# Batch statistics of the late key/value groups: from matmuls over squares to BatchNorm passes over row tiles

## What was changed

The statistics of the late groups are no longer made from the transposed x. A new input holds the late rows with rows on partitions. The sync queue brings it in as 256 tiles of 128 x 512 float32 through four buffers, and VectorE takes one BatchNorm statistics pass over each and gathers eight of them into the mean and variance of 128 rows. ScalarE and VectorE work on four columns of those, 1024 numbers of a group go to HBM, and one load spreads them into the key workspace. The passes of a group are at every second tick for the first group and at every third for the others, up to a window ahead of the group's matmuls. The key and value matmuls start later (tick 52, not 12), at one for each 1.6 and 1.5 ticks, with 112 ticks to a group. Between the last key matmul, VectorE's keys and the first value matmul lie ticks 50, 53 and 56 of a group (before: 72, 72 and 77).

```diff
-WINDOW = 117
-WINDOW_0 = 12
-SQUARES_AT = {1 + 4 * part: part for part in range(8)}
-STAT_AT = {6 + 4 * part: part for part in range(8)}
-STAT_COPY_AT, VARIANCE_AT = 35, 46
-KEY_AT = {41 + c: c for c in range(NCHUNK)}
-INVERSE_AT, SCALED_MEAN_AT, KEYS_AT = 51, 56, 72
-VALUE_AT = {77 + c: c for c in range(NCHUNK)}
-VALUES_AT, TRANSPOSES_AT, VALUE_COPY_AT = 108, 113, 114
+WINDOW = 112
+WINDOW_0 = 52
+def stats_tick(g, i):
+    return 14 + 2 * i if g == NEARLY else 80 + 96 * (g - NEARLY - 1) + 3 * i
+STATS_AT = {stats_tick(g, i): (g, i) for g in range(NEARLY, NGROUP) for i in range(32)}
+GATHER_AT = {stats_tick(g, 8 * n + 7) + 1: (g, n) for g in range(NEARLY, NGROUP) for n in range(4)}
+INVERSE_AT = {stats_tick(g, 31) + 2: g for g in range(NEARLY, NGROUP)}
+SCALED_MEAN_AT = {stats_tick(g, 31) + 4: g for g in range(NEARLY, NGROUP)}
+KEY_AT = {1 + 8 * c // 5: c for c in range(NCHUNK)}
+KEYS_AT = 53
+VALUE_AT = {56 + 3 * c // 2: c for c in range(NCHUNK)}
+VALUES_AT, TRANSPOSES_AT, VALUE_COPY_AT = 104, 107, 108
...
-                def stat_part(g, part, xs):          # TensorE
-                    t.wait_ge(d_sq, 8 * (g - NEARLY) + part + 1)
...
-                        t.matmul(st[32 * h:32 * h + 32, :], ones[:, 0:32], x,
-                                 start=(c < 2), stop=(c >= 30))
-                        ins = t.matmul(st[64 + 32 * h:96 + 32 * h, :], ones[:, 0:32],
-                                       sq[:, (c % 4) * 512:(c % 4 + 1) * 512],
-                                       start=(c < 2), stop=(c >= 30))
...
-                def squares(g, part, xs):            # VectorE
-                    x = xs[:, (part % 2) * 2048:(part % 2 + 1) * 2048]
-                    v.tensor_tensor(sq, x, x, OP.mult).then_inc(d_sq, 1)
+                def late_stats(g, i):
+                    k = 32 * (g - NEARLY) + i
+                    v.wait_ge(c_tm[k % NTM], 16 * (k // NTM + 1))
+                    if k == 0:
+                        v.wait_ge(d_ag, 8)
+                    elif i % 8 == 0:
+                        v.wait_ge(d_ga, k // 8)
+                    v.bn_stats(stats[:, (i % 8) * 6:(i % 8 + 1) * 6], xtm[k % NTM]).then_inc(d_bs, 1)
+
+                def gather_stats(g, tile):
+                    n = 4 * (g - NEARLY) + tile
+                    v.wait_ge(d_bs, 8 * n + 8)
+                    if g > NEARLY:
+                        v.wait_ge(d_mr, g)
+                    v.bn_aggr(mvk[:, 2 * tile:2 * tile + 2], stats[:]).then_inc(d_ga, 1)
...
+                def spread_stats(k):                 # GpSimd's queue
+                    g.wait_ge(c_row, 16 * (k + 1))
+                    g.wait_ge(d_v, NEARLY + k)
+                    g.dma_start(kBC, stscr[k % 2:k % 2 + 1, :].partition_broadcast(128)).then_inc(c_st, 16)
...
+                s.wait_ge(p_q, 64)                   # the sync queue
+                for n in range(32 * (NGROUP - NEARLY)):
+                    if n >= NTM:
+                        s.wait_ge(d_bs, n - NTM + 1)
+                    s.dma_start(xtm[n % NTM], xrow[n // 8][:, (n % 8) * 512:(n % 8 + 1) * 512]).then_inc(
+                        c_tm[n % NTM], 16)
+                    if n >= 32 and n % 32 == 5:
+                        store_stats(n // 32 - 1)
+                store_stats(NGROUP - NEARLY - 1)
```

More of the change, by code:

```diff
@@ L27 @@
 NX = 5
+NTM = 4
 NA = 10
@@ L206, in build_nc @@
     xown = nc.dram_tensor("xown", [1024, D], F32, kind="ExternalInput").ap()
+    xrow = nc.dram_tensor("xrow", [32, 128, D], F32, kind="ExternalInput").ap()
     xt = nc.dram_tensor("xt", [NGROUP, 128, NCHUNK * 512], F32, kind="ExternalInput").ap()
@@ L218, in build_nc @@
     out_d = nc.dram_tensor("out", [32, 128, 1024], F32, kind="ExternalOutput").ap()
-    stscr = nc.dram_tensor("stscr", [2, 2048], F32).ap()
+    stscr = nc.dram_tensor("stscr", [2, 1024], F32).ap()
     held = contextlib.ExitStack()
@@ L242, in build_nc @@
         mvo = left(held, "mvo", [128, 16], F32)
+        mvk = left(held, "mvk", [128, 8], F32)
+        st8 = left(held, "st8", [128, 8], F32)
         negmuo = left(held, "negmuo", [128, 8], F32)
@@ L302, in build_nc @@
         xl = [xnT[:, i * 4096:(i + 1) * 4096] for i in range(NL)]
-        sq = xnT[:, 20480:22528]
-        stat4 = xnT[:, 20480:24576].bitcast(F32).rearrange("p (k h n) -> p k h n", k=2, h=2)
+        xtm = [xnT[:, 20480 + i * 1024:21504 + i * 1024].bitcast(F32) for i in range(NTM)]
         bbf = qr[:, 32768:36864]
@@ L391, in build_nc @@
             c_xl = [sem(f"c_xl{i}") for i in range(NL)]
-            d_sq, p_sq, p_eq, p_vq = sem("d_sq"), sem("p_sq"), sem("p_eq"), sem("p_vq")
+            p_eq, p_vq = sem("p_eq"), sem("p_vq")
+            c_tm = [sem(f"c_tm{i}") for i in range(NTM)]
+            d_bs, d_ga = sem("d_bs"), sem("d_ga")
             a_sqf, d_as, d_ax, c_mask = (sem(n) for n in ("a_sqf", "d_as", "d_ax", "c_mask"))
-            d_ms, c_row, c_st = sem("d_ms"), sem("c_row"), sem("c_st")
-            p_st, a_st, p_mu, a_mu, p_ex = (sem(n) for n in ("p_st", "a_st", "p_mu", "a_mu", "p_ex"))
+            c_row, c_st = sem("c_row"), sem("c_st")
+            p_mu, a_mu, p_ex = (sem(n) for n in ("p_mu", "a_mu", "p_ex"))
             d_mm, d_var, a_lnk, a_rsk, d_mr = (sem(n) for n in ("d_mm", "d_var", "a_lnk", "a_rsk", "d_mr"))
@@ L451, in weight_sums @@
                     ins.then_inc(p_S, 1)
-                def stat_part(g, part, xs):
-                    t.wait_ge(d_sq, 8 * (g - NEARLY) + part + 1)
[L456 to L459, removed]
-                        t.matmul(st[32 * h:32 * h + 32, :], ones[:, 0:32], x,
-                                 start=(c < 2), stop=(c >= 30))
-                        ins = t.matmul(st[64 + 32 * h:96 + 32 * h, :], ones[:, 0:32],
-                                       sq[:, (c % 4) * 512:(c % 4 + 1) * 512],
-                                       start=(c < 2), stop=(c >= 30))
[L465 to L468, removed]
                 def mean(g):
@@ L550, in late_part @@
                         return
[L551 to L557, removed]
                     if o in KEY_AT:
@@ L561, in late_part @@
                             t.wait_ge(c_wkvl, 16)
-                            t.wait_ge(a_st, g - NEARLY + 1)
+                            t.wait_ge(a_vt, g)
                         jq = 4 * (g - NEARLY) + c // 8
+                        if c % 8 == 0:
+                            t.wait_ge(c_xl[jq % NL], 16 * (jq // NL + 1))
                         ins = t.matmul(kvb, wkv_late(c, 0), xl[jq % NL][:, (c % 8) * 512:(c % 8 + 1) * 512],
@@ L878, in early_squares @@
                                  bias=0.0, scale=1.0).then_inc(a_sqf, 1)
[L880 to L883, removed]
                 def copy_mean(g):
@@ L893, in inverse_std, with late_inverse_std @@
                     s.activation(kC[:], kC[:], AF.Exp, bias=0.0, scale=-0.5).then_inc(a_rsk, 1)
+                def late_inverse_std(g):
+                    s.wait_ge(d_ga, 4 * (g - NEARLY) + 4)
+                    if g > NEARLY:
+                        s.wait_ge(c_row, 16 * (g - NEARLY))
+                    variances = mvk[:].rearrange("p (t k) -> p t k", k=2)[:, :, 1]
+                    s.activation(st8[:, 4:8], variances, AF.Ln, bias=eps_t[:], scale=1.0).then_inc(a_lnk, 1)
+                    s.wait_ge(a_lnk, g + 1)
+                    s.activation(st8[:, 4:8], st8[:, 4:8], AF.Exp, bias=0.0, scale=-0.5).then_inc(a_rsk, 1)
                 def copy_values(g):
@@ L940, in late_part @@
                 def late_part(tick):
+                    if tick in INVERSE_AT:
+                        late_inverse_std(INVERSE_AT[tick])
                     g, o = late_tick(tick)
@@ L943, in late_part @@
                         return
[L944 to L947, removed]
                     if o == VALUE_COPY_AT:
@@ L1060, in early_sums @@
                         v.tensor_tensor(kC if last else accs, accs, sqf, OP.add).then_inc(d_as, 1)
-                def squares(g, part, xs):
-                    if 8 * (g - NEARLY) + part >= 1:
-                        v.wait_ge(p_sq, 8 * (g - NEARLY) + part)
-                    x = xs[:, (part % 2) * 2048:(part % 2 + 1) * 2048]
-                    v.tensor_tensor(sq, x, x, OP.mult).then_inc(d_sq, 1)
+                def late_stats(g, i):
[9 more added lines that the diff above has]
+                    v.wait_ge(d_bs, 8 * n + 8)
+                    if g > NEARLY:
+                        v.wait_ge(d_mr, g)
+                    v.bn_aggr(mvk[:, 2 * tile:2 * tile + 2], stats[:]).then_inc(d_ga, 1)
                 def variance(g):
@@ L1073, in variance @@
                     v.tensor_tensor(kC[:], esb, kC[:], OP.subtract).then_inc(d_var, 1)
[L1075 to L1083, removed]
                 def scaled_mean(g):
@@ L1087, in scaled_mean, with late_scaled_mean @@
                     v.tensor_tensor(kB[:], kB[:], kC[:], OP.mult).then_inc(d_mr, 1)
+                def late_scaled_mean(g):
+                    v.wait_ge(a_rsk, g + 1)
```

(31 more changed lines are left out.)

## What the kernel has to compute

```python
def layernorm(x): return (x - mean(x)) / sqrt(var(x) + 1e-5)      # over the 4096 columns

# x: (8192, 4096) float32; 32 query heads of 128, one key head and one value head
n = layernorm(x)
q, k, v = (n @ wq) as 32 heads of 128, n @ wk, n @ wv              # k and v: (8192, 128)
scores = q @ k.T / sqrt(128), causal                               # for each head
x = x + concat(softmax(scores) @ v) @ wo
n = layernorm(x)
x = x + n @ W_base.T + b_base + lora(n)                            # 8 experts, top 2, rank 16
```

## Where the time went without the edit

| | before |
|---|---|
| median of 3 runs | 3067.57 us (2721.36 to 3179.96) |
| profiled execution, span of the slowest core | 2718.0 us |
| the other cores in it | 2710.5 to 2717.7 us |
| TensorE matmuls busy | 2591.5 us, 95% |
| VectorE busy | 1798.3 us, 66% |
| ScalarE busy | 1500.1 us, 55% |
| DMA, mean rate | 93 GB/s |

### Its profile

How to read it: one execution, slowest core, us unless ns; L and a number is a source line. 1 busy time by engine, 2 the same in 40 slices (tenths; PEclk the granted TensorE clock), 3 DMA queues, 4 the chain that set the end, 5 groups by cost and what they waited for, 6 DMA issues and landing times.

```text
span 2718.0 us, 41585 instructions; the slowest of 8 cores (2710.5 to 2718.0 us)
## 1 busy us (share of the span) xinstructions
PE 2591.5 (95%) x12443; PEld 1154.5 (42%) x12647; DVE 1798.3 (66%) x2426; ACT 1500.1 (55%) x1707; POOL 177.6 (7%) x300
## 2 busy tenths in 40 slices
PE   3999999998799999999999999999999999999998
PEld 2444444443343434343444444334444444444444
DVE  6676666664888787877777777662322224877776
ACT  5443333333699999999999999991211111110110
POOL 0000000000000000000000000000000000222221
PEclk8999999999999999999999999999999999999999
DMA  9867766754221303030303020307666665688884
GB/s 279 145 113 125 131 112 119 125 110 81 62 47 32 57 23 63 17 63 17 63 17 63 17 47 17 63 1 145 159 155 145 144 147 125 105 137 128 132 121 72
DMA packets 63784, 252.84 MB, mean 93 GB/s; under 512 B 7344, under 2 KB 7472, under 8 KB 48592
## 3 DMA queue, kind: packets, MB, share of 16 engines
q0 software_dynamic: 42048, 190.66, 42.0%
q1 hardware_dynamic: 21520, 59.50, 6.6%
HBM read 390.64 MB, written 33.62 MB: 156 GB/s over the span
## 4 chain that ended last, share of the span: by engine, by line
PE 82%; DVE 6%; issue 5%; ACT 4%; DMA 2%; DVEq 0%; ACTq 0%; SPq 0%; POOL 0%; POOLq 0%
PE big L654 16%; PE big L522 15%; PE bank L618 13%; PE big L604 12%; PE big L747 9%; ACT uring L937 4%; PE bank L747 4%; PE big L501 2%; PE bank L573 2%; DMA qr<-xown 2%; PE big L499 2%; PE big L732 2%; PE bank L564 1%; DVE kwork L1143 1%; PE big L626 1%
## 5 line engine op out<-in xcount | busy, mean ns | idle before, releaser
L937 ACT ACTIVATE uring<-big,shift 128x1024 bf16<-128x1024 f32 (+1 forms) x1056 | 1085.5, 1124 | 85.2 <-PE big L604 67.5
L604 PE MATMUL big<-qr,KV 128*128 128x512 bf16 x2020 | 608.2, 380 | 24.4 <-ACT uring L937 11.2
L618 PE MATMUL bank<-uring,KV 128*128 128x512 bf16 x2047 | 598.5, 381 | 26.8 <-DVE praw L1183 23.6
L522 PE MATMUL big<-xnT,wq 128*128 128x512 bf16 x2003 | 454.8, 382 | 13.2 <-DVE xnT L1036 6.2
L654 PE MATMUL big<-qr,KV 128*128 128x512 bf16 x1792 | 391.3, 379 | 0.0
L604 PEld LDWEIGHTS big<-qr,KV 128*128 128x128 bf16 x2080 | 186.7, 98 | 317.1 <-issue 142.9
L618 PEld LDWEIGHTS bank<-uring,KV 128*128 128x128 bf16 x2080 | 201.4, 98 | 279.3 <-issue 44.1
L522 PEld LDWEIGHTS big<-xnT,wq 128*128 128x128 bf16 x2048 | 200.5, 99 | 253.1 <-issue 21.8
L1143 DVE TENSOR_TENSOR kwork<-kwork,uring 128x2048 bf16<-128x2048 bf16 x204 | 249.6, 1224 | 65.7 <-ACT uring L937 63.1
L654 PEld LDWEIGHTS big<-qr,KV 128*128 128x128 bf16 x1792 | 174.2, 98 | 204.8
L1255 DVE SCALAR_TENSOR_TENSOR xs<-big,bt,xs 128x512 f32<-128x512 f32 x64 | 48.0, 751 | 311.5 <-PE big L654 275.5
(11 more groups left out here) (220 smaller groups left out, 2725.7 us busy)
## 6 DMA issues: line engine op xcount, KB each, us to landing
wq<-wqh POOLq DMA_DIRECT2D x32, 1024.0 KB, 11.2
xnT<-xt POOLq DMA_DIRECT2D x32, 1024.0 KB, 8.3
KV<-wbh POOLq DMA_DIRECT2D x64, 512.0 KB, 8.2
KV<-woh POOLq DMA_DIRECT2D x56, 512.0 KB, 9.8
qr<-xown SPq DMA_DIRECT2D x8, 2048.0 KB, 22.1
qr<-xt POOLq DMA_DIRECT2D x16, 1024.0 KB, 9.6
xe<-xt POOLq DMA_DIRECT2D x16, 1024.0 KB, 10.0
xs<-xownt SPq DMA_DIRECT2D x64, 256.0 KB, 7.1
```

What stands on the lines that cost most here:

```text
L522: ins = t.matmul(qps[hid % 2], wq[ot % 2][:, c * 128:(c + 1) * 128], xnT[:, c * 1024 + hh * 512:c * 1024 + (hh + 1) * 512], start=(c == 0) ...
L604: ins = t.matmul(to, key_tile(j), qr[:, 4096 + e * 512:4096 + (e + 1) * 512], start=True, stop=j < e)
L618: ins = t.matmul(ppv, value_tile(j), u_t(b, 1, i), start=(j == 0), stop=(j == e))
L937: s.activation(u_t(b, len(tiles)), big[BUF["scores", b]][:, 0:n], AF.Exp, bias=shift[:], scale=SCALE).then_inc(a_exp, 1)
```

## Expected

It took ScalarE's exponentials and TensorE to share the limit during attention, with VectorE not far behind. From 2721 us it took off 25 for TensorE's relief and added 7 for VectorE's load: 2703 us, range 2675 to 2735.

## Measured

New time over old: 1.0352, so slower.

The changed kernel is slower. Its time is 1.0352 of the time before, 95% interval 1.0305 to 1.0400. Its median of four runs is 2878.28 us (2811.59 to 3051.74) against 2896.72 us (2721.36 to 3179.96). The medians mislead, since both hold runs in which a whole die was slowed; the ratio compares the undisturbed ones, 2811.59 and 2825.80 against 2721.36 and 2725.87.

What follows compares the result with a forecast made beforehand.

Steps and rivals of the forecast that it cites:

- 25 for TensorE's freed matmuls: In attention, half of ScalarE's gap to its ceiling should come back: some 25 us, ticks of 1.10 us falling to about 1.075.
- 7 for VectorE's early load: From 720 to 840 us, VectorE is 83 to 88% busy; the first group's passes add 0.3 us a tick, some 7 us lost.
- come over the sync queue, which is idle then: During attention, the 67 MB read by the BatchNorm passes were said to travel on an idle sync queue.
- The prediction's way to a slower kernel: VectorE or late row tiles hold the exponentials' slots and the hand-over stalls TensorE; nothing gained, 2740 us.
- the 7 MB of column loads at 650 us: At 650 us, loads beside which row tiles might arrive late, part of the way to 2740 us.
- a tighter hand-over of keys and values: Three ticks instead of five, stalling TensorE by 1.5 us twice in each of eight groups, part of the way to 2740 us.
- VectorE as the limit of the first 300 us: After squares end, VectorE gets passes, 0.3 then 0.2 us a tick; 95% full until about 1000 us, which holds.
- TensorE's freed 78 us: In attention, 512 statistics matmuls leave TensorE, 39.2 + 39.2 = 78 us, but the gain was put at only some 25 us.
- ScalarE's ceiling: In attention, ScalarE's work in 60 us: 55.6 with statistics, 57.4 without, 59.0 at 1740 us with no late work.
- the 256 passes: BatchNorm passes of 512 elements added to VectorE in attention, put at 0.61 us each, about 155 us.

## Looking back

### Why the prediction was wrong

**The main cause.** The changed kernel stores the 1024 statistics of each late group to HBM as 4-byte pieces at neighbouring addresses, and such a store holds up the core's other DMA transfers for tens of us. Behind six of the eight stores VectorE waits for row tiles, 91 us in all. TensorE then waits for VectorE's copies (57.4 us before multiplications with the values) and for exponentials (45.7 us before scores), and ScalarE for scores and for slots that VectorE frees (205.7 us in all, 85.2 before). With nothing changed but the layout of that store, 32 bytes to a partition in place of eight pieces of 4, the kernel took 2711.9 us instead of 2811.6 and 2825.8, and the waits fell from 94.4 to 5.2 us. (The numbers then reach the keys and values in another order; a kernel that uses this layout has to put them right.) Adding a store of 1024 neighbouring 4-byte pieces per group to that kernel brought it back to 2802.3 us; with as many pieces 512 bytes apart it took 2710.2. The hold-up isn't tied to row tiles either: added to the kernel before, such a store made the load that spreads the statistics land in 22.9 us, not 4.5, and cost 113 us.

**The step that failed.** The prediction forecast 2703 us, 2675 to 2735. Its sum, 2721 less 25 for TensorE's freed matmuls and plus 7 for VectorE's early load, had no term for the store at all, which cost some 108 us (1.0352 of the time before with it as 4-byte pieces, 0.9956 as 32-byte pieces). It said that the 67 MB of tiles "come over the sync queue, which is idle then", and counted what the queue carries, not what stands between the tiles. The store had replaced four rows of 2 KB; its line in the changed kernel has `"(t p) -> p t"` beside a permission for non-contiguous access. The Trainium skill, page "DMA: Bandwidth & Descriptors", section "Rules for kernel authors", says that a strided last dimension becomes one descriptor per element, and that it should be made contiguous. The trace agrees on the count: 7168 more packets under 512 bytes in the changed kernel than with 32-byte pieces (19728 against 12560), which is 8 x 896: a store has 1024 pieces in place of 128.

**The step on the other side.** The prediction's way to a slower kernel, 2740 us, named a full VectorE or late row tiles, and blamed the 7 MB of column loads at 650 us and a tighter hand-over of keys and values. Late tiles it was; the reason and the size were not. Before 700 us the waits for tiles were 2.8 us, and with the same column loads, the same 67 MB and the same hand-over the kernel with 32-byte pieces waited 5.2 us for tiles in all and wasn't slower than before.

**What was right, once the store is taken out.** Taking the statistics matmuls off TensorE was to give back 25 us, and VectorE's added passes were to cost 7 in the first groups; the kernel with 32-byte pieces is 12 us faster than before (0.9956), where 18 were forecast. The two parts can be read from the exponentials done in three stretches of the kernel with 32-byte pieces, against the kernel before. From 660 to 960 us the slowest core did 236 against 245: 9 ticks, about 10 us, where 7 were forecast. VectorE is 56.0 us busy of 60 just after 720 us, and TensorE's waits for its copies rose from 15.2 to 28.0 us there. From 960 to 1560 us it did 556 against 545, 12 us gained; after that its remaining 260 ticks took 1.034 us, not 1.055, some 5 us more. So the relief gave back some 17 us where 25 were forecast. Sum: 7 us, and the last exponential starts at 1828.8 us instead of 1836.5; at the median of the eight cores it is 1823.0 instead of 1834.1, so these parts are good to some 4 us. VectorE as the limit of the first 300 us, and TensorE's freed 78 us giving a fraction of themselves against ScalarE's ceiling, both hold in kind; each was off by a few us. In the changed kernel itself neither shows. One size was read too low: the 256 passes were put at 155 us, 0.61 each, from passes at the start of the kernel that follow one another and overlap (mean 0.68 us, 38.8 us for 64). Spread over attention they took 173.6 us, 0.68 each.

**The clock** made it a little worse. Where all engines waited, the granted clock fell: a mean of 0.80 from 1260 to 1320 us in the changed kernel and 1.00 with 32-byte pieces; full speed is 2.4 GHz and the lower level 1.2. Between the two kernels lie some 108 us, and 89 us of waits for tiles; how the rest divides between a slower clock, the waits for the spread load and refilling the pipeline wasn't separated.

### What to carry to other kernels

When a change moves a few numbers through HBM, look at the pieces and where they land, not at the bytes: 4 KB cost 11 to 14 us per group here because neighbouring pieces of 4 bytes were written one by one, and the same number of pieces 512 bytes apart, or the same bytes in pieces of 32, cost nothing measurable. The sign in a profile is that every engine is idle together, DMA moves less than in a good stretch, and the waits begin shortly behind one small transfer of the same kind. A transfer with little slack pays for it on another queue too, though less here (2774.0 us, not 2811.6 and 2825.8), so a stream that feeds an engine every 3 us should either have buffers for the delay (which no run here tried) or no such store beside it.

### What the runs showed of the hardware

- Around such a store single packets of other transfers take far longer. In the changed kernel's slowest core 98 of some 30500 packets of row tiles between 720 and 1640 us took over 3 us, up to 9.5, with a median of 0.084; on the eight cores it was 58 to 98. 95 of the 98 were begun within 25 us behind a store. With the store in 32-byte pieces, or with 1024 pieces 512 bytes apart added to that, not one packet on any core did. How fast the pieces are begun doesn't tell the stores apart: of the changed kernel's last one, and of the last one with pieces 512 bytes apart, over 1000 were begun within 2 us.
- The hold-up reaches other queues. With the store on GpSimd's queue the tiles on the sync queue waited 63.2 us on one core, 28.4 to 57.7 on three others. And with the store on the sync queue 38 of the 3456 packets of 8 KB on GpSimd's queue took over 3 us, up to 20.2, with a median of 0.63; with 32-byte pieces none did. The Trainium skill, page "DMA: Bandwidth & Descriptors", section "Rules for kernel authors", says that spreading DMAs over issuing engines brings no bandwidth since all run on the same 16 DMA engines. That one queue's store slows the other queue's packets here agrees with it.
- Pieces of 32 bytes, 128 to a store, and 4-byte ones at a distance of 512 bytes are both under 512 bytes and cost nothing measurable (2711.9 and 2710.2 us). The Trainium skill, page "DMA: Bandwidth & Descriptors", section "Specifications", says that under 512 bytes the DMA engine reads, modifies and writes. That alone doesn't tell these stores apart: the runs do. 4-byte pieces cost when they lie 4 bytes apart and not when they lie 512 apart; pieces of 32 bytes lie side by side too and don't cost, but they are also only 128 to a store, and a store of 128 neighbouring 4-byte pieces wasn't run. Whether the hold-up arises in the DMA engines or in the memory stays open. Distances between 4 and 512 bytes weren't tried, so the runs don't tell pieces side by side from pieces crowded into the same 4 KB.
